# Where the transposes stand among the second products of a mixture-of-experts block

**Profiler page.** One profiled execution on the slowest core, in us unless ns is written; L12 is line 12 of the kernel. 1 busy time (PEld: TensorE's weight loads), 2 busy tenths in 40 slices (PEclk: granted clock), 3 DMA queues, 4 the chain that ended last, 5 costly groups with the idle time before them and its releaser, 6 DMA issues.

```text
span 1022.6 us, 14416 instructions
## 1 busy us (share of the span) xinstructions
PE 986.3 (96%) x5065; PEld 831.1 (81%) x5066; DVE 501.4 (49%) x668; ACT 331.4 (32%) x440; POOL 258.9 (25%) x360
## 2 busy tenths in 40 slices
PE   8798999999999999999999999969999999999998
PEld 6687888888888888888888888858887888889787
DVE  6684551163245164146245164156735796389411
ACT  6622441252144144144144144122501222122223
POOL 1111211111211121112211121122634254424531
PEclk9989999999999999999999999979999999999999
DMA  8764439818934976952994985982667547674658
GB/s 333 268 219 150 155 129 412 299 28 333 394 114 160 399 282 240 392 198 80 401 351 155 407 287 225 366 266 70 206 185 176 172 144 206 170 222 145 202 148 228
DMA packets 98788, 238.20 MB, mean 233 GB/s; under 512 B 10048, under 2 KB 64576, under 8 KB 83840
## 3 DMA queue, kind: packets, MB, share of 16 engines
q1 hardware_dynamic: 90528, 214.54, 57.9%
q0 software_dynamic: 8080, 23.07, 9.5%
q10 hardware_dynamic: 144, 0.11, 0.0%
HBM read 129.96 MB, written 111.94 MB: 237 GB/s over the span
## 4 chain that ended last, share of the span: by engine, by line
PE 68%; DMA 15%; DVE 7%; SPq 5%; issue 3%; ACT 2%; POOL 0%; ACTq 0%; DVEq 0%; POOLq 0%
PE gate_ps L1131 12%; PE up_ps L1131 12%; DMA w_raw<-in_w13T 10%; PE y_ps L1122 9%; PE head_ps L1750 7%; PE head_ps L1754 6%; PE head_ps L1751 6%; PE y_ps L1125 4%; SPq L492 3%; PE hT_ps L1152 2%; DMA ring<-filters 1%; DMA block_row<-in_x,first_row 1%; PE xT_ps L1111 1%; DVE w_lo L837 1%; PE head_ps L1769 1%
## 5 line engine op out<-in xcount | busy, mean ns | idle before, releaser
L1131 PE MATMUL gate_ps<-front 128*128 128x512 f32 x560 | 177.6, 399 | 1.1 <-ACT front L646 0.7
L1131 PE MATMUL up_ps<-front 128*128 128x512 f32 x560 | 173.2, 391 | 0.0
L1750 PE MATMUL head_ps<-split,ring 128*128 128x256 f32 (+1 forms) x459 | 160.1, 349 | 6.2 <-DMA ring<-filters 4.6
L1754 PE MATMUL head_ps<-split,ring 128*128 128x256 f32 (+1 forms) x459 | 155.9, 340 | 1.2 <-DVE split L1552 1.1
L1751 PE MATMUL head_ps<-split,ring 128*128 128x256 f32 (+1 forms) x459 | 154.6, 337 | 0.0
L829 DVE TENSOR_TENSOR hidden<-silu,up_ps 128x1024 f32<-128x1024 f32 x35 | 42.7, 1221 | 211.5 <-ACT silu L665 211.5
L1131 PEld LDWEIGHTS up_ps<-front 128*128 128x128 f32 x560 | 105.7, 189 | 22.5
L1131 PEld LDWEIGHTS gate_ps<-front 128*128 128x128 f32 x560 | 102.9, 190 | 21.9 <-DVE front L967 1.7
L562 POOL DMA_INDIRECT acc<-y_row,put x35 | 67.4, 1925 | 206.3 <-ACT y_row L658 205.3
L665 ACT ACTIVATE silu<-gate_ps 128x1024 f32<-128x1024 f32 x35 | 35.8, 1024 | 255.1 <-PE up_ps L1131 255.1
L1122 PE MATMUL y_ps<-w_hi,hT_hi 128*128 128x512 f32 x280 | 112.2, 401 | 2.1 <-ACT hT_hi L652 1.2
(11 more groups left out here) (241 smaller groups left out, 1452.4 us busy)
## 6 DMA issues: line engine op xcount, KB each, us to landing
filters<-rows SPq DMA_DIRECT2D x56, 1568.0 KB, 18.8
w_raw<-in_w13T SPq DMA_DIRECT2D x32, 1024.0 KB, 10.9
ring<-filters SPq DMA_DIRECT2D x15, 1536.0 KB, 6.6
w_raw<-in_w2T SPq DMA_DIRECT2D x16, 1024.0 KB, 6.0
ring<-filters SPq DMA_DIRECT2D x144, 64.0 KB, 4.1
ring<-filters SPq DMA_DIRECT2D x12, 768.0 KB, 4.7
ring<-filters SPq DMA_DIRECT2D x15, 384.0 KB, 3.6
ring<-filters SPq DMA_DIRECT2D x9, 512.0 KB, 4.0
```

The lines of the kernel that those rows point to most:

```text
L1131: last = nc.tensor.matmul(o[:, n, :], a[:, k, :], b[:, k, t, n * 512:(n + 1) * 512], start=(k == 0 and a is xT_hi and b is w13_hi), stop=( ...
L1750: nc.tensor.matmul(place, kernel_hi, x_hi, start=(u == 0 and a == 0), stop=False)
L1754: nc.tensor.matmul(place, kernel_hi, x_lo, start=False, stop=False)
```

**Starting point.**

- time, median of 3: 1021.98 us (1021.27 to 1023.61)
- the profiled execution, its own time: 1024.27 us
- its span in the profile: 1022.6 us
- TensorE (PE) busy: 986.3 us, 96% of the span
- weight loads (PEld) busy: 831.1 us, 81%
- VectorE busy: 501.4 us, 49%
- ScalarE busy: 331.4 us, 32%
- GpSimd busy: 258.9 us, 25%
- granted TensorE clock, mean: 0.984 of full

**Task.**

```python
logits = x @ gate_w.T
top_logit, top_idx = jax.lax.top_k(logits, TOP_K)
gw = softmax(top_logit)
for e in range(8):
    we = sum(where(top_idx == e, gw, 0), axis=1)
    gate = silu(x @ w1[e].T)          # F = 1024
    up = x @ w3[e].T
    y = gate * up @ w2[e].T           # back to D = 512
    out = out + we[:, None] * y
```

**Patch.** In the loop body the two groups of transposes go, and `down_turning` issues the same 12 transposes one at a time, each behind one of the 24 second products: the 4 of the rows behind products 0 to 3, the 8 of the middle values behind products 14 to 21. The waits for the rows and for the middle values stand in front of the first transpose of each set. The three blocks ahead of the loop and the last `down` behind it keep their form.

```diff
+ROWS_TURNED_AT, HIDDEN_TURNED_AT = 0, 14
...
+            def down_turning(g, w2_count):
+
+                pe.wait_ge(y_ok, g - 1 + FREE)
+                pe.wait_ge(w2_ok, w2_count)
+                pe.wait_ge(hT_hi_ok, g)
+                products = [(hT_hi, b, k) for k in range(KF) for b in (w2_hi, w2_lo)] + [(hT_lo, w2_hi, k) for k in range(KF)]
+                for n, (h, b, k) in enumerate(products):
+                    if n == 2 * KF:
+                        pe.wait_ge(hT_ok, g)
+                    last = nc.tensor.matmul(y_ps[:, :], h[:, k, :], b[:, k, :], start=(n == 0), stop=(n == len(products) - 1))
+                    turned = n - ROWS_TURNED_AT
+                    if turned == 0:
+                        pe.wait_ge(row_in, 16 * (g + 2))
+                    if 0 <= turned < KD:
+                        turn = nc.tensor.transpose(xT_ps[:, turned * P:(turned + 1) * P], block_row[:, turned * P:(turned + 1) * P], ident[:, :])
+                    if turned == KD - 1:
+                        turn.then_inc(xT_done, 1)
+                    turned = n - HIDDEN_TURNED_AT
+                    if turned == 0:
+                        pe.wait_ge(hT_ok, g)
+                        pe.wait_ge(hidden_ok, g + 1)
+                    if 0 <= turned < KF:
+                        turn = nc.tensor.transpose(hT_ps[:, turned, :], hidden[:, turned * P:(turned + 1) * P], ident[:, :])
+                    if turned == KF - 1:
+                        turn.then_inc(hT_done, 1)
+                last.then_inc(down_done, 1)
+
             def body(e, g, first):
...
-                next_rows(g + 1)
-                down(g - 1, 2 * e if first else 2 * e + 2)
-                turn_hidden(g)
+                down_turning(g, 2 * e if first else 2 * e + 2)
```

**Effect.** Slower: a run takes 0.61% more time than it did.

The kernel became slower: 1028.37 us (median of 5, 1026.95 to 1030.76) against 1021.5 us (median of 5, 1020.41 to 1023.61). The ratio on record is 1.0061 with a 95% interval of 1.0046 to 1.0075, which is 6.2 us; the medians are 6.9 us apart. The profiled execution took 1026.95 us, the fastest of the five, with a span of 1025.3 us; the mean granted clock was 0.986 (0.984 before), and in the loop, from 100 to 656 us, 1.00 in both, so the clock isn't the cause.

What follows compares the result with a forecast made beforehand. TensorE, never resting in the loop, was taken as the bound. Removing 1.31 us and adding 1.32 us a pass sums to 0.3 us over 32 passes, nothing; the forecast was 1022.3 us, range 1017.5 to 1028.5.

Steps and rivals of the forecast that it cites:

- likeliest case: Whole launch: time stays within 0.2% of before, forecast at 1022.3 us; chance 0.44.
- the rival for a slower time: Loop's product-transpose switches: each costs 20 ns that groups hide, 320 more give 6.4 us, 1028.4 us; slower by over 0.2%: 0.31.
- the sum itself: Loop transposes: 1.31 us removed from a pass, 1.32 us added; over 32 passes 0.3 us, nothing.
- TensorE never rests in the loop: Loop on TensorE: each matmul starts as the last lets go, so a transpose's cost in its new place decides.
- A transpose in a group costs one bare weight load: Grouped transposes: 0.23, 0.43 and 0.88 us for 2, 4 and 8, so 0.11 us each, nothing fixed.
- The idea of the bare load: Transposes on TensorE: each is so short that the weight load behind it can't hide, 0.11 us each.
- A lone transpose then costs again 0.11 us: Among second products: it hides its own load, bares the next product's; 12 x 0.11 = 1.32 us a pass.
- The waits move, but bind nowhere: Within a pass: middle values are ready at 415.77, product 14 would end near 417.2, so no wait adds time.
- The row transposes end 0.9 us later: Row transposes in a pass: they end about 0.9 us later, far ahead of their use in the next pass.

**Why the prediction was right in its range and wrong in its likeliest case.**

The forecast was 1022.3 us, with a range of 1017.5 to 1028.5, and no change as the likeliest case. The kernel took 1028.37 us, just inside the upper end, which had been set by the rival for a slower time; the sum itself missed by 6.1 us.

The main cause of the slower time is the isolation of the transposes. A transpose followed by a product of 512 columns costs TensorE 0.116 to 0.117 us, one followed by another transpose 0.109, and products near transposes start a few ns late. Grouped, 2 of the 12 transposes of a pass have a product behind them; one at a time, all 12 have. A steady pass grew from 17.68 to 17.82 us, 4.5 us over 32 passes, of the 6.9 us between the medians. Without the isolation, at the same places but in groups, the pass was 17.68 us again. The second cause is that the ends of the second products and of the row transposes come later, which TensorE pays for at changes of expert.

- **TensorE never rests in the loop, so the change is worth what a transpose costs in its new place.** Right for the steady passes: no other engine entered their length.
- **A transpose in a group costs one bare weight load, 0.11 us, with nothing fixed for the group.** The average is right, the second half isn't, and here the first step failed. The trace before holds it already: the group of eight starts at 419.20 and the product behind it at 419.99, 0.03 us into the last transpose, so seven take 0.109 us each; the last one takes 0.116. That fixed part and the products that start late make the two groups 1.36 us a pass (17.68 less 72 products of 0.2267) and not 1.31. Rounding starts to 10 ns, on groups of 2, 4 and 8, hid it. The idea of the bare load fits the loads after: the lone transpose's load runs under the product ahead, and that of the product behind it starts only with the transpose.
- **A lone transpose then costs again 0.11 us, so 12 of them 1.32 us for 1.31 us.** This is the term of the sum that was mis-sized, since a line through groups was drawn on to 1, a case that no row held. Twelve lone transposes cost 1.41 us where the same twelve in groups cost 1.32, and the products near them lose 0.09 us where they lost 0.04: 1.50 us for 1.36, 0.14 us a pass. Parts of the change add up: with the 4 row transposes alone the pass was 17.73 us, with the 8 others alone 17.78, with both 17.82.
- **The waits move, but bind nowhere.** Wrong, the second step that failed. It looked at the users of the transposed tiles, which were in time within a pass, but not at who waits for the end of the second products. That end comes later in the pass, since 8 transposes stand ahead of it. ScalarE splits the next w2 only then, VectorE splits the filters behind that, SyncE stores the filters, and the next expert's first weights queue behind the stores; the stores were issued 26.5 us after the start of the expert's first pass, 25.5 before. At some changes of expert TensorE waits for these weights. With all transposes at their new places but in groups, where the steady pass was unchanged, the launch still took 1024.67 us against 1021.96. With the filters split ahead of w2, so that their stores no longer wait for the second products, the same groups took 1021.24 us at the new places and 1020.69 at the old ones.
- **The row transposes end 0.9 us later, far ahead of their use.** The 0.9 us is right, and TensorE's own use of the rows wasn't late. But ScalarE takes the transposed rows before it splits a new expert's weights, and now waits for them in each pass. Three changes of expert that were free before cost about 0.25 us each; with the row transposes alone moved, 0.32 to 0.37.
- **The way to slower: 20 ns for each of 320 more switches, 6.4 us, 1028.4 us.** Its mechanism is the one that bore out, a price for going from a transpose back to a product that groups hide, but smaller: each of the 310 added places in 31 passes cost 14 ns (0.14 us a pass over 10), 4.3 us together. The rest of the 6.9 us is the later end of the second products and of the rows, so that the measured time meets this rival's number is in part chance.

The 0.31 for slower was too low beside 0.44 for no change: 5 ns on each transpose already uses up the 2 us (0.2%) that the forecast called no change.

What stays open: why a transpose costs 7 to 8 ns more with a product behind it than with a transpose, why the products near transposes start late, and how the remaining 2.4 us divides between the late stores and the late rows in the changed kernel. Single launches scatter by more than these parts (before 1019.4 to 1025.7 us in 23 executions).

**What to carry to other kernels.**

Moving a short matmul into the shade of long ones gains nothing where its cost is the bare weight load of whatever comes next: that load is bare in either place. When work is put into the middle of a run of matmuls, ask also what waits for the end of that run, and follow it across engines and through the DMA queue to the next stage; a delay of 1 us there can come back as a wait of TensorE some 50 us later. A price averaged over groups isn't the price of a single one: ask what the last of the group costs, for a lone one is always the last. Where hundreds are at stake a few ns each decide the outcome.

**What the hardware showed.**

A 128 x 128 transpose of 4-byte values among products of 128 x 512 costs 0.109 us with another transpose behind it and 0.116 to 0.117 us with a product behind it, whether it ends a group of 2, 4 or 8 or stands alone, at a granted clock of 1.00 (2.4 GHz) in these stretches. The weight load for a transpose starts 0.14 us behind that of the product ahead of it (416.42 and 416.56) and runs under that product. The Trainium skill tells of this in "TensorE: Matmul & The Clock Gate", in the row on the engine's queue of its first table: loads are pulled ahead of matmuls in flight, as the trace shows. To place transposes of another tile inside an open accumulation cost nothing in the steady pass as long as they stood in groups: 17.68 us with and without.
